# Products with V in pairs of key tiles, probabilities by causal width, and four pieces of set-up moved

## The chip, the cores and the metric

The kernel runs on one core of a Trainium2 chip. The metric is the device time of one execution in microseconds (us); the kernel before took 978.47 us in the median of 3 runs (972.98 to 980.7).

## The reference

The input x has 4 batches of 512 positions with 512 features. One transformer layer with the norm behind each half is computed, in float32:

```python
# attention: 32 query heads, 8 key/value heads, head size 16, groups of 4 query heads
q, k, v = x @ Wq.T, x @ Wk.T, x @ Wv.T          # then rope on q and k
logits = einsum('bhqd,bhkd->bhqk', q, k) / 4     # masked causally
out = einsum('bhqk,bhkd->bhqd', softmax(logits), v)
x = layernorm(x + out @ Wo.T)
# feed-forward, 1792 wide; every weight is base + mean|w - base| * sign(w - base)
x = layernorm(x + (silu(x @ W1.T) * (x @ W3.T)) @ W2.T)
```

## The kernel before, in words

**Prologue (to 34.8 us).** x of batch 0 and the projection weights are loaded and split into a high and a low part (fp32r). PE projects three tiles of 128 rows: all keys, and two tiles of queries (`FIRST`). `first_tile` ropes each on DVE, and ACT and DVE in turn split it into three bf16 parts; SP copies the parts, 16 rows at a time, into the stacked operands `Ks` and `Qs` (6 DMAs a tile). A product of stacked operands (96 rows) gives logits at fp32 precision. `wo` lands in the tail of `Qs`.

**Attention (34.8 to 490 us): sections of 8 steps.** Section b handles batch b. One step belongs to each of the 8 groups of 4 heads, and in a step every engine walks 11 units, n = 0 to 10. In step st PE interleaves three groups (`section` of the tensor block):

- `pass1` of group st: logits of 128 queries against their causal keys, U1 = 4x128, 2x256, 2x256, four of 384 and four of 512 columns. DVE reduces each to row maxima (`maxima`, one custom instruction and a read of the accumulator per head). The logits lie in 2 banks, so pass1 of unit n waits until DVE has finished unit n-2.
- `pass2` of group st-2: the transposed logits, 128 keys against the causal queries (U2: 512, 384, 256 and 128 columns for key tiles t = 0 to 3), with the negative maxima as three more rows of `Qs` (DMA `Qs<-mT`) and a product with `mkw` for the mask. ACT takes the exponential of each into `Pt` (`exp_unit`), out of 3 banks.
- `pv`: the product of `Pt` with V, where V is the fixed operand, 32 columns wide (16 of V, and ones that give the denominator), and 4 heads lie beside each other in the array. `Pt` has two buffers for the four key tiles. PE issues pv(t=0) behind unit 6 and pv(t=1) behind unit 9 of the group's own pass2 step, pv(t=2) and pv(t=3) behind units 0 and 2 of the step after.

Beside these, steps 0, 1, 2, 4, 5 and 6 project one tile of this batch or the next one (`PROJECT`, 12 products of 512 columns at units 3, 5, 7, 8). DVE ropes it at units 9, 10 and 0 of the next step (`rope_products`), POOL and ACT split it, SP stacks it. Steps 4 to 7 of a later section project the output of the batch before (`project_out`), which DVE adds to x in y (`add_out`, `statistics`). `o_copy` takes the product with V out of its bank into `Oe` at unit 4 of ACT; pv(t=0) of the next group waits for it. POOL and ACT also sum |w - base| for the feed-forward coefficients (two chunks a step, DMA `co<-wall`, `diff`, `abs_sum`) in steps 0 to 6 of sections 0 to 2.

All these places are written by hand and are the same in every section; each engine and each DMA queue (SP's alone here) works in order. In section 0, step 1 DVE also splits `wo`: `woH[:, k]` and `woL[:, k]` behind units 2, 4, 6 and 8. The normal x of the four batches (`y<-x`, 1 MB each) is loaded in steps 4 to 7 of section 0. `SPLIT_X` places DVE's high parts of the next batch's transposed x. A last section without pass1 ends the groups 30 and 31 and turns y.

**Feed-forward (490 to 980 us).** 14 weight tiles in pairs, 4 batches each; PE is busy all the time. The change doesn't touch it.

## Time and profile before

| | |
|---|---|
| median of 3 runs | 978.47 us |
| lowest, highest | 972.98, 980.7 us |
| span of the profiled execution | 980.3 us |
| the profiled execution's own time | 980.7 us |
| PE busy | 897.7 us |
| DVE, ACT, POOL busy | 713.0, 346.3, 271.0 us |
| prologue, attention, feed-forward | to 34.8, to 490, to 980 us |

The profile is one execution, taken by the hardware profiler. Its page gives busy time by engine and, in 40 slices of 24.5 us, the busy tenths of each engine, the granted clock of PE and the DMA traffic. The trace behind it can be asked for the instructions in order of time, for what ended each idle stretch, and for busy time in chosen stretches. PE's matmuls are pipelined: a product of 512 columns is shown 0.39 us long and the next starts 0.23 us after it, so times of PE are best read from start to start. The first product of unit 0 of pass1 (4 of 128 columns) marks where a step begins: 34.78, 44.02, 58.08, 74.09, ... and 455.29 for the 32nd.

### The profile page before, as it was taken

What the parts mean: (1) busy time and instruction counts of PE and PEld (TensorE: products, weight loads), DVE (VectorE), ACT (ScalarE), POOL (GpSimd) and SP (SyncE); (2) the same over time, 40 slices, a digit from 0 to 9 for tenths busy, and PEclk for the clock granted to TensorE, in tenths of its full rate; (3) what the DMA queues carried; (4) which work ended last, traced back from release to release, by engine and by line L of the source; (5) the groups of instructions that cost most, each with busy time, mean ns of one, the idle gap of its engine ahead of it and who ended that gap; (6) DMA issues with size and microseconds to landing.
All of it is one profiled execution on the core that took longest, in us unless ns stands there. A gap on an engine that the chain in (4) does not pass through costs nothing.

```text
span 980.3 us, 15521 instructions
## 1 busy us (share of the span) xinstructions
PE 897.7 (92%) x5186; PEld 609.7 (62%) x5186; DVE 713.0 (73%) x1875; ACT 346.3 (35%) x673; POOL 271.0 (28%) x334
## 2 busy tenths in 40 slices
PE   4489998799998999899899999999999999999993
PEld 3244444355444545444577888888888888888882
DVE  7677776656776767766559878777877787778776
ACT  3136665655665556654921111111111111111114
POOL 2136435744457442411432110011001100110011
PEclk9669999989997999999999999999999999999997
DMA  6937876745568623520340111011101110110004
GB/s 201 155 95 179 250 194 193 174 125 138 116 192 189 152 74 84 106 67 28 128 162 19 46 65 65 1 64 64 64 0 64 64 64 0 64 64 0 1 1 172
DMA packets 49691, 95.27 MB, mean 97 GB/s; under 512 B 11424, under 2 KB 25760, under 8 KB 48608
## 3 DMA queue, kind: packets, MB, share of 16 engines
q1 hardware_dynamic: 49632, 94.53, 34.9%
q8 instruction: 32, 0.52, 0.2%
q14 instruction: 27, 0.22, 0.1%
HBM read 66.72 MB, written 14.02 MB: 82 GB/s over the span
## 4 chain that ended last, share of the span: by engine, by line
PE 71%; DVE 14%; DMA 4%; issue 4%; SPq 2%; ACT 2%; POOL 1%; ACTq 0%; DVEq 0%; POOLq 0%
PE PS L1001 18%; PE PS L1002 18%; PE PS L1003 18%; PE PS L1100 6%; PE PS L1127 5%; DVE masked L853 5%; PE PS L1117 4%; PE PS L1119 2%; DMA Qs<-parts 2%; SPq L362 1%; DMA o_dram<-Oe 1%; DVE rp L845 1%; DMA xraw<-xt 1%; DVE bnst L879 1%; DVE y L874 1%
## 5 line engine op out<-in xcount | busy, mean ns | idle before, releaser
L853 DVE CUSTOM_DVE_ANT_0 masked<-PS,mkw 128x384 bf16<-128x384 f32 (+3 forms) x512 | 230.8, 486 | 114.5 <-PE PS L1100 111.8
L636 ACT ACTIVATE Pt<-PS 128x512 f32<-128x512 f32 (+1 forms) x352 | 191.4, 562 | 166.0 <-PE PS L1119 145.2
L1001 PE MATMUL PS<-XH,WH 128*128 128x512 f32 x448 | 174.5, 390 | 3.1 <-DVE XL L808 3.1
L1100 PE MATMUL PS<-Ks,Qs 96*128 96x384 bf16 (+3 forms) x512 | 136.2, 319 | 44.6 <-DVE negM L853 29.8
L1002 PE MATMUL PS<-XL,WH 128*128 128x512 f32 x448 | 174.3, 389 | 0.0
L1003 PE MATMUL PS<-XH,WL 128*128 128x512 f32 x448 | 174.3, 389 | 0.0
L588 ACT ACTIVATE sg<-PS 128x512 f32<-128x512 f32 x56 | 33.6, 599 | 369.4 <-PE PS L1003 369.4
L1117 PE MATMUL PS<-Qs,Ks 99*128 99x256 bf16 (+3 forms) x512 | 142.0, 311 | 1.9 <-DMA Qs<-mT 1.2
L752 DVE TENSOR_TENSOR y<-PS,y 128x512 f32<-128x512 f32 x224 | 139.4, 681 | 0.0
L482 POOL TENSOR_TENSOR Wr<-Wr 128x512 f32<-128x512 f32 x42 | 54.1, 1315 | 306.4 <-DMA Wr<-wall 306.4
L1100 PEld LDWEIGHTS PS<-Ks,Qs 96*128 96x128 bf16 x512 | 41.9, 100 | 147.2 <-DVE negM L853 100.0
L1127 PE MATMUL PS<-Pt,V 128*32 128x512 f32 (+3 forms) x1024 | 97.9, 456 | 6.0 <-ACT Oe L643 3.8
L1119 PE MATMUL PS<-idb,mkw 128*128 128x128 bf16 x512 | 101.6, 224 | 0.0
L1001 PEld LDWEIGHTS PS<-XH,WH 128*128 128x128 f32 x448 | 84.1, 188 | 21.3 <-DVE XL L808 3.8
L1003 PEld LDWEIGHTS PS<-XH,WL 128*128 128x128 f32 x448 | 84.1, 188 | 17.4
L1002 PEld LDWEIGHTS PS<-XL,WH 128*128 128x128 f32 x448 | 84.1, 188 | 17.4
L1001 PE MATMUL PS<-WH,hH 128*128 128x512 f32 x224 | 87.5, 390 | 0.2 <-POOL hL L567 0.2
L1002 PE MATMUL PS<-WL,hH 128*128 128x512 f32 x224 | 87.2, 389 | 0.0
L1003 PE MATMUL PS<-WH,hL 128*128 128x512 f32 x224 | 87.2, 389 | 0.0
L741 DVE TENSOR_TENSOR hf<-PS,hb 128x512 f32<-128x512 f32 x53 | 36.7, 692 | 66.2 <-PE PS L1003 66.1
L515 POOL TENSOR_TENSOR co<-co 128x512 f32<-128x512 f32 x42 | 53.9, 1283 | 64.8 <-DMA co<-wall 64.7
L1119 PEld LDWEIGHTS PS<-idb,mkw 128*128 128x128 bf16 x512 | 51.8, 101 | 25.2 <-issue 3.7
(107 smaller groups left out, 1230.0 us busy)
## 6 DMA issues: line engine op xcount, KB each, us to landing
co<-wall SPq DMA_DIRECT2D x42, 512.0 KB, 5.4
Wr<-wall SPq DMA_DIRECT2D x42, 512.0 KB, 4.9
Qs<-parts SPq DMA_DIRECT2D x90, 128.0 KB, 3.9
o_dram<-Oe SPq DMA_DIRECT2D x32, 256.0 KB, 3.3
Oc<-o_dram SPq DMA_DIRECT2D x16, 256.0 KB
y<-x SPq DMA_DIRECT2D x4, 1024.0 KB, 8.4
Inv<-inv_dram SPq DMA_DIRECT2D x16, 256.0 KB
xraw<-xt SPq DMA_DIRECT2D x14, 256.0 KB, 4.4
```

What stands on the lines that cost most here:

```text
L482: pool.tensor_tensor(w[:, 0], w[:, 0], w[:, 1], ALU.subtract).then_inc(w_diff, 1)
L515: pool.tensor_tensor(co[:, c % 2, 0], co[:, c % 2, 0], co[:, c % 2, 1], ALU.subtract).then_inc(co_diff, 1)
L636: act.activation(Pt[:, t % 2, h:h + m, P * t:S], PS[:, BANKS_P2[(g[0] * NU + n) % 3], 0:m * w].rearrange("p (m w) -> p m w", m=m), ACT.Exp ...
L752: dve.tensor_tensor(yt, PS[:, BANK_Y + t, :], yt, ALU.add).then_inc(y_free, 1)
L853: least = dve.tensor_tensor_reduce(masked[:, (g[0] * NU + n) % 2, i * w:(i + 1) * w], bank, mkw[:, S - w:S], -1.0, -MASKED, ALU.add, ALU.m ...
L1001: pe.matmul(dst, stH, moH, start=(k == 0), stop=False)
L1002: pe.matmul(dst, stH, moL, start=False, stop=False)
L1003: return pe.matmul(dst, stL, moH, start=False, stop=(k == n - 1))
L1100: last = pe.matmul(bank[:, i * w:(i + 1) * w], Qs[0:ROWS, GH * g[1] + h0 + i, P * t:P * (t + 1)], Ks[0:ROWS, g[1], 0:w], start=True, stop= ...
L1117: pe.matmul(bank[:, i * w:(i + 1) * w], Ks[0:ROWS + 3, g[1], P * t:P * (t + 1)], Qs[0:ROWS + 3, GH * g[1] + h0 + i, P * t:S], start=True, ...
L1119: last = pe.matmul(bank[:, i * w:i * w + P], mk, idb[:], start=False, stop=True)
L1127: last = pe.matmul(PS[32 * h:32 * (h + 1), BANK_O, P * t:S], V[:, t, g[1], :], Pt[:, t % 2, h, P * t:S], start=(t == 0), stop=(t == QT - 1 ...
```

## The change

1. `pv` takes a pair of key tiles: pair 0 (t = 0, 1) behind unit 10 of the group's own pass2 step (`PV_EARLY = 10`), pair 1 (t = 2, 3) behind unit 1 of the next (`PV_LATE = 1`). `Pt` becomes four buffers, each as wide as its key tile's causal queries (20 KB a partition instead of 16), and ACT waits for a free buffer only at t = 0 and t = 2.
2. `co`, the coefficients' buffer, is laid into the last quarter of y. So x of batch 3 is loaded in step 0 of section 3, behind the last coefficient; x of batches 0 to 2 in steps 5 to 7 of section 0.
3. `wo` lands in `Oc`. ACT takes its high parts and POOL its low ones in step 0 of section 0; DVE no longer does.
4. The first three tiles are interleaved on DVE (`first_tiles`), the second in the buffer `xraw`; ACT's queue issues three of the second tile's six DMAs.
5. `SPLIT_X`: the high parts of chunks 2 and 3 move from step 3, units 9 and 10, to step 4, units 0 and 1.

The other new constants name places that are the same as before.

```diff
+OUT_AT = {7: (0,), 9: (1,), 10: (2, 3)}
+PV_LATE, PV_EARLY = 1, 10
-SPLIT_X = {(2, 10): (0, 1), (3, 9): (2,), (3, 10): (3,)}
+SPLIT_X = {(2, 10): (0, 1), (4, 0): (2,), (4, 1): (3,)}
...
-                co = sb1("co", [P, 2, 2, 512], F32)
-                Pt = sb1("Pt", [P, 2, GH, S], F32)
+                Pt_all = sb1("Pt", [P, GH * sum(S - P * t for t in range(QT))], F32)
...
+            co = y[:, (B - 1) * QT:, :].rearrange("p (c w) s -> p c w s", c=2)
...
-                            if not sec.prev and st >= NKV - B:
-                                n = st - (NKV - B)
+                            if not sec.prev and st > NKV - B:
+                                n = st - (NKV - B) - 1
                                 sp.dma_start(y[:, QT * n:QT * (n + 1), :], x[n]).then_inc(xn_in, 16)
+                            if sec.cur and not sec.nxt and st == 0:
+                                sp.wait_ge(co_abs, 3 * NCO + 2)
+                                sp.dma_start(y[:, (B - 1) * QT:, :], x[B - 1]).then_inc(xn_late, 16)
...
+                            if not sec.prev and st == 0:
+                                for k in range(KT):
+                                    pool.wait_ge(wo_high, k + 1)
+                                    pool.tensor_tensor(woL[:, k], raw_o[:, k], woH[:, k].bitcast(F32), ALU.subtract
+                                                       ).then_inc(wo_split, 1)
...
+                            if not sec.prev and st == 0:
+                                act.wait_ge(wo_in, 16)
+                                for k in range(KT):
+                                    act.activation(woH[:, k], raw_o[:, k], ACT.Copy).then_inc(wo_high, 1)
...
-                        if h == 0:
-                            act.wait_ge(pv_done, g[0] * QT + t + 1)
+                        if h == 0 and t % 2 == 0:
+                            act.wait_ge(pv_done, g[0] * 2 + t // 2 + 1)
...
+                        if n == 1:
+                            for part, done in ((1, mid_out), (2, lo_out)):
+                                act.wait_ge(done, n + 1)
+                                for m in range(6):
+                                    if Q_PARTS[m] == part:
+                                        act.dma_start(Qs[HD * m:HD * (m + 1), 0:8, :], first_parts(n)[:, part, :]
+                                                      ).then_inc(q_in[0], 16)
...
+                    def first_tiles():
+                        for i in range(3):
+                            first_product(0, i)
+                        first_add(0)
+                        for n in range(len(FIRST)):
+                            nxt = n + 1 < len(FIRST)
+                            if nxt:
+                                first_product(n + 1, 0)
+                            first_rest(n)
+                            if nxt:
+                                first_product(n + 1, 1)
+                            first_low(n)
+                            if nxt:
+                                first_product(n + 1, 2)
+                                first_add(n + 1)
...
-                                if not sec.prev and st == 1 and n in (2, 4, 6, 8):
...
-                                    a = link(dve.tensor_copy(woH[:, k], raw_o[:, k]))
-                                    dve.wait_ge(chain, a)
-                                    dve.tensor_tensor(woL[:, k], raw_o[:, k], woH[:, k].bitcast(F32), ALU.subtract
-                                                      ).then_inc(wsplit, 1)
...
-                    def pv(g, t):
-                        if t == 0:
+                    def pv(g, pair):
+                        if pair == 0:
                             pe.wait_ge(o_out, g[0] + 1)
-                        pe.wait_ge(exped, g[0] * NU + LAST2[t] + 4)
-                        for h in range(GH):
+                        pe.wait_ge(exped, g[0] * NU + LAST2[2 * pair + 1] + 4)
+                        for t in (2 * pair, 2 * pair + 1):
+                            for h in range(GH):
...
-                                if n == 0 and g3:
-                                    pv(g3, 2)
-                                if n == 2 and g3:
-                                    pv(g3, 3)
+                                if n == PV_LATE and g3:
+                                    pv(g3, 1)
...
-                                if n == 6 and g2:
+                                if n == PV_EARLY and g2:
                                     pv(g2, 0)
-                                if n == 9 and g2:
-                                    pv(g2, 1)
```

How the products with V move on PE, at the end of a step and the start of the next (line 1127 before and 1198 after is pv; 1100 and 1170 pass1; 1117, 1119 and 1187, 1189 pass2). Before:

```order
L1127 MATMUL PS<-Pt,V 32x384 x4
L1100 MATMUL PS<-Ks,Qs 128x512
L1117 MATMUL PS<-Qs,Ks 128x128
...
L1119 MATMUL PS<-idb,mkw 128x128
L1100 MATMUL PS<-Ks,Qs 128x128 x4
L1117 MATMUL PS<-Qs,Ks 128x512
L1119 MATMUL PS<-idb,mkw 128x128
L1127 MATMUL PS<-Pt,V 32x256 x4
L1100 MATMUL PS<-Ks,Qs 128x256 x2
```

And of the change:

```order
L1170 MATMUL PS<-Ks,Qs 128x512
...
L1189 MATMUL PS<-idb,mkw 128x128
L1198 MATMUL PS<-Pt,V 32x512 x4
L1198 MATMUL PS<-Pt,V 32x384 x4
L1170 MATMUL PS<-Ks,Qs 128x128 x4
L1187 MATMUL PS<-Qs,Ks 128x512
L1189 MATMUL PS<-idb,mkw 128x128
L1170 MATMUL PS<-Ks,Qs 128x256 x2
L1187 MATMUL PS<-Qs,Ks 128x512
L1189 MATMUL PS<-idb,mkw 128x128
L1198 MATMUL PS<-Pt,V 32x256 x4
L1198 MATMUL PS<-Pt,V 32x128 x4
```

The two wide products stand as one block ahead of the next step's first pass1, and the two narrow ones as one block behind unit 1; none is left among units 2 to 9.

DVE in step 1 of section 0 (L853 before, L900 after: maxima; L861, L908: max_copy), from unit 2 on. Before:

```order
L853 ISA masked,negM<-PS,mkw 128x256
L853 ISA negM 128x1
L947 CAST woH<-Qs 128x512
L949 TENSOR_TENSOR woL<-Qs,woH 128x512
L853 ISA masked,negM<-PS,mkw 128x384
L853 ISA negM 128x1
L861 COPY mT<-PS 48x128
L853 ISA masked,negM<-PS,mkw 128x384
```

And of the change:

```order
L900 ISA masked,negM<-PS,mkw 128x256
L900 ISA negM 128x1
L900 ISA masked,negM<-PS,mkw 128x384
L900 ISA negM 128x1
L908 COPY mT<-PS 48x128
L900 ISA masked,negM<-PS,mkw 128x384
```

The split of wo is gone from between the maxima.

## Rows read from the trace of the kernel before

**Rows 1.** The page: granted clock in 40 slices; groups by line (busy, mean | idle before).

```profile
PEclk9669999989997999999999999999999999999997
L853 DVE CUSTOM_DVE_ANT_0 masked<-PS,mkw 128x384 bf16<-128x384 f32 (+3 forms) x512 | 230.8, 486 | 114.5 <-PE PS L1100 111.8
```

**Rows 2.** Busy by engine in single steps (length, PE PEld DVE ACT POOL, PEclk, DMA, GB/s).

```profile
34.78:44.02 9.24, 8.01 (x28) 4.34 (x29) 6.53 (x31) 0.41 (x1) 1.28 (x1) 0.66 0.95 174
44.02:58.08 14.06, 9.69 (x34) 5.06 (x35) 13.64 (x43) 2.48 (x8) 4.90 (x7) 0.64 0.60 189
98.98:111.64 12.66, 11.83 (x96) 6.02 (x94) 9.64 (x38) 8.65 (x18) 6.90 (x9) 1.00 0.74 224
177.88:190.86 12.98, 9.81 (x89) 4.42 (x86) 9.13 (x38) 8.83 (x19) 8.99 (x11) 1.00 0.73 166
190.86:210.59 19.73, 17.85 (x108) 9.40 (x106) 10.89 (x40) 9.43 (x20) 10.67 (x16) 0.83 0.55 168
210.59:226.38 15.79, 15.00 (x107) 8.08 (x106) 10.87 (x40) 8.71 (x18) 6.89 (x10) 1.00 0.59 122
292.35:308.32 15.97, 13.51 (x88) 5.69 (x86) 11.19 (x40) 8.94 (x19) 10.47 (x12) 0.68 0.82 188
404.62:416.58 11.96, 9.82 (x89) 4.42 (x87) 8.72 (x37) 7.66 (x15) 5.23 (x8) 1.00 0.52 105
470.00:490.60 20.60, 18.07 (x181) 10.63 (x173) 11.41 (x19) 19.84 (x42) 8.99 (x8) 1.00 0.35 126
```

**Rows 3.** PE in order of time, around products with V (start, length).

```profile
261.90 0.22 PE L1119 MATMUL PS<-idb,mkw 128*128 128x128 bf16 x1
262.05 1.07 PE L1127 MATMUL PS<-Pt,V 128*32 128x512 f32 x8
263.05 0.39 PE L1100 MATMUL PS<-Ks,Qs 96*128 96x512 bf16 x1
...
269.98 0.42 PE L1127 MATMUL PS<-Pt,V 128*32 128x128 f32 x8
270.33 0.34 PE L1100 MATMUL PS<-Ks,Qs 96*128 96x384 bf16 x1
```

**Rows 4.** PE's weight loads in order of time, at the first of these products.

```profile
262.05 0.16 PEld L1127 LDWEIGHTS PS<-Pt,V 128*32 128x32 f32 x8 [0.21 <-issue]
```

**Rows 5.** PE in order of time: idle before units 2 and 3, and before pv(t=0).

```profile
101.15 0.39 PE L1100 MATMUL PS<-Ks,Qs 96*128 96x256 bf16 x2 [0.33 <-DVE negM L853]
102.67 0.34 PE L1100 MATMUL PS<-Ks,Qs 96*128 96x384 bf16 x1 [0.50 <-DVE negM L853]
...
411.87 1.06 PE L1127 MATMUL PS<-Pt,V 128*32 128x512 f32 x8 [1.23 <-ACT Oe L643]
```

**Rows 6.** Waits of the whole span (us in total, times, longest).

```profile
PE PS L1127 <- ACT Oe L643: 3.8, 3, 1.6
```

**Rows 7.** DVE in order of time: units 10, 0 and 1 across a step's start.

```profile
404.36 0.69 DVE L853 CUSTOM_DVE_ANT_0 masked<-PS,mkw 128x512 bf16<-128x512 f32 x1
404.97 0.08 DVE L853 DVE_READ_ACCUMULATOR2_ANT negM<- 128x1 f32 x1
405.09 0.69 DVE L843 TENSOR_TENSOR rp<-PS,sn 64x512 f32<-64x512 f32 x1
405.80 0.29 DVE L853 CUSTOM_DVE_ANT_0 masked<-PS,mkw 128x128 bf16<-128x128 f32 x1
...
406.76 0.69 DVE L845 TENSOR_TENSOR rp<-PS,sn 64x512 f32<-64x512 f32 x1
407.48 0.42 DVE L853 CUSTOM_DVE_ANT_0 masked<-PS,mkw 128x256 bf16<-128x256 f32 x1
```

**Rows 8.** DVE in order of time, wo's split in step 1 of section 0.

```profile
47.31 0.43 DVE L947 CAST woH<-Qs 128x512 fp32r<-128x512 f32 x1
47.77 1.68 DVE L949 TENSOR_TENSOR woL<-Qs,woH 128x512 fp32r<-128x512 f32 x1
49.37 0.55 DVE L853 CUSTOM_DVE_ANT_0 masked<-PS,mkw 128x384 bf16<-128x384 f32 x1
49.85 0.08 DVE L853 DVE_READ_ACCUMULATOR2_ANT negM<- 128x1 f32 x1
```

**Rows 9.** POOL in order of time, its first coefficient difference.

```profile
42.30 1.28 POOL L515 TENSOR_TENSOR co<-co 128x512 f32<-128x512 f32 x1 [29.79 <-DMA co<-wall]
```

**Rows 10.** Busy by engine, two stretches of the prologue (columns as in rows 2).

```profile
22.00:24.00 2.00, 0.00 (x0) 0.00 (x0) 1.95 (x3) 0.00 (x0) 0.00 (x0) 0.98 1.15 115
...
32.00:34.00 2.00, 0.00 (x0) 0.00 (x0) 0.66 (x1) 0.00 (x0) 0.00 (x0) 0.50 1.14 117
```

**Rows 11.** SP in order of time, the second tile's six DMAs.

```profile
24.80 3.79 SPq L362 DMA_DIRECT2D Qs<-masked x6
```

**Rows 12.** PE in order of time, the first pass1, and the stall of 193.46.

```profile
34.78 1.03 PE L1100 MATMUL PS<-Ks,Qs 96*128 96x128 bf16 x6 [14.03 <-DMA Qs<-masked]
...
193.46 0.39 PE L1100 MATMUL PS<-Ks,Qs 96*128 96x256 bf16 x2 [1.37 <-DVE negM L853]
```

**Rows 13.** Waits between 190 and 211 us (columns as in rows 6).

```profile
DVE xH L833 <- DMA xraw<-xt: 2.5, 1, 2.5
```

More of the change, by code:

```diff
@@ L460, in _ @@
                         for part in range(3):
-                            stacks(tile, 0, r, part)
+                            if r != 1 or part == 0:
+                                stacks(tile, 0, r, part)
                     sections(Run(sp, section))
@@ L988, in _ @@
                     dve.wait_ge(xsplit, KT)
[L989 to L990 removed]
+                    first_tiles()
                     sections(Run(dve, section))
```

129 lines of the change are left out of this document (79 added, 50 removed).

## The prediction

> **What bounds the kernel now.** I read the page first. PE is busy 92% of the span, and all of it from 500 us on, where nothing changes; the granted clock is low in early slices [rows 1]. So the question is what sets the pace of the attention part, and there I took busy time step by step, from one first product of pass1 to the next. A step that projects takes 12.66 us, with PE 11.83 us busy and DVE 9.64, ACT 8.65, POOL 6.90; one that projects the output too takes 15.79 us with PE at 15.00 [rows 2]. PE is the bound there, with 0.8 us of idle time a step. Step 3 of each section projects nothing and still takes 11.96 to 15.97 us, with PE only 9.8 us busy where the clock is full [rows 2]: it is set by waits, and in 5 steps (step 3 four times, step 7 of section 0) the reader is to see room.
>
> Which waits: PE's order of time shows them at the start of a step, 0.33 us ahead of unit 2 and 0.50 us ahead of unit 3, each for DVE's maxima, and in three steps up to 1.6 us ahead of pv(t=0), for ACT's copy of the group before [rows 5, 6]. The first is a pile on DVE. At the end of a step it has the rope products between the maxima: behind a step's start at 404.62 it is still at unit 10 and gets to unit 1 at 407.48, 2.9 us later [rows 7]. DVE as a whole has slack (it waits 111.8 us for pass1 in all [rows 1]); only this place is crowded.
>
> **What a product with V costs.** The masking product starts at 261.90, and one of its size passes in 0.06 us; pv(t=0) starts 0.15 us after it, so 0.09 us are lost. It then holds PE for 1.00 us with 512 columns, and the one with 128 columns for 0.35 us [rows 3]. The slope between them is 0.65 us over 384 columns, 0.217 for 128, so 0.87 of the 1.00 is streaming and 0.13 fixed. A block of these products costs 0.22 us beside its streaming, and there are 128 blocks: 28 us. The change makes 64 of them.
>
> **The terms**, against the profiled execution (980.7 us, span 980.3; 2.2 us above the median).
>
> 1. *64 seams become seams inside a pair.* Bounds: nothing is saved if a seam inside costs the same; 64 x 0.22 = 14 us if it costs nothing. Within a block the second four products of a head follow the first four with no gap visible in the 1.00 us [rows 3], which is nearest to a seam of the new kind; so I take 0.16 us each, 10 us. The Trainium skill ("TensorE: Matmul & The Clock Gate", section "The mechanism") speaks against it: weight loads overlap running products only where the row groups differ, and here all four heads use all rows. The trace shows the 8 loads of a block recorded within 0.16 us ahead of it [rows 4]; by that rule this term would be 64 x (0.22 - 0.16) = 4 us.
>
> 2. *The crowd at a step's start.* Pair 0 stands 1.75 us long (1.00 + 0.78 for the two widths, less the seam) between unit 10 and the next unit 0. DVE uses it to end unit 10 and the rope product. Counted from pass1 of unit 10: DVE ends unit 10 and the rope product at 1.9 us (a maximum over 512 columns 0.61 us from start to start, a rope product 0.7 [rows 7]); unit 0's pass1 is done at 2.8 instead of 1.1; maxima, the third rope product and unit 1's maxima end at 5.1. PE with pair 1 behind unit 1 (0.9 us) reaches unit 3 at 4.8. So 0.3 to 0.4 us of the 0.83 are left. Some 14 steps project without an output product: 14 x 0.45 = 6 us. In the 12 steps with output products, six of them (0.23 us each, 1.4 us) already stand behind unit 10 and give DVE that time, so I take 0.
>
> 3. *Steps 3 (and step 7 of section 0).* The wait for ACT's copy (1.23 us in [rows 5]) goes: pair 0 comes at unit 10, the copy at unit 4. PE's work falls to 9.4 us. But between units 3 and 9 no product with V is left, PE needs 3.3 us there and DVE's maxima 4.4 (four of 0.48 [rows 8] and four of 0.61), so DVE sets that stretch, and ACT with 8.8 us of work [rows 2] and 1.2 us of gap while pair 0 runs comes to 10. I take 10.2 us a step instead of 12.0 to 13.0, beyond term 1 some 1.6 us: 5 x 1.6 = 8 us.
>
> 4. *wo off DVE.* The step from 44.02 to 58.08 is DVE's: 13.64 of 14.06 us busy [rows 2]. Four times a copy and a subtraction stand in it; the first takes from 47.31 to 49.37, 2.06 us [rows 8], the second as long, the two last 1.1 each, 6.3 us in all. What is left is 7.8 us of DVE, and PE at the low clock needs its 9.7. So 4.4 us. ACT's four copies (0.63 each) and POOL's four subtractions (1.3 each) take their place before 42.30, while POOL waits 29.79 us for the coefficients' first load [rows 9]: nothing. If that cover were gone it would delay POOL by 5 us, once.
>
> 5. *The first tiles.* DVE's order brings the second tile's three parts 1.5 us earlier, and ACT issues three DMAs that cost SP 0.6 us each (3.79 us for six [rows 11]). But the DMA engines move 115 GB/s from 22 us on and still 117 at 32 us [rows 10], and the 12 copies of 128 KB of two tiles fill 13 us at that rate; pass1 starts when the last lands, at 34.78 [rows 12]. Between 0 (the rate binds) and 3.3 us (the issues bind) I take 0.5. The Trainium skill ("DMA: Bandwidth & Descriptors", section "Issuing engines are not separate DMA queues") has transfers of both queues share the same 16 engines, with only issuing time saved; by it the term is 0.
>
> 6. *Stalls and clock.* The step 190.86 to 210.59 took 19.73 us, its neighbour of the same content 15.79. DVE waited 2.5 us for x's third chunk, PE idled 1.37 us behind it [rows 12, 13], and the step's mean clock of 0.83 makes 6.7 us at 1.2 GHz [rows 2]. The high part now comes two units later, plus pair 0: the chunk should be there. In the step from 292.35 the clock was low too (0.68), 15.97 us instead of 11.96 [rows 2], behind 1.5 us of idle time at the step's start. Both together are 8 us; other drops can come in their place, so I count 5.
>
> 7. *What it costs.* The last section is ACT's (19.84 of 20.60 us busy [rows 2]), and there exp of the next group waits for the whole of pair 0: 1 us, twice. x of batch 3 goes in a step with 0.52 of DMA share, nothing; x of batches 0 to 2 leaves one step of section 0, nothing. Sum -2.
>
> Sum: 10 + 6 + 8 + 4.4 + 0.5 + 5 - 2 = 32 us, which is 949 from 980.7, and 947 against the median. As the terms partly share the same idle time I forecast **950 us**, 28 below the median.
>
> **The rivals.**
>
> *A. Seam or DVE take the gain.* The seam inside a pair costs what one between blocks does, and DVE's order replaces PE's slack: terms 1 and 2 go, 16 us. That gives 966. For it: DVE has 9.6 of 12.7 us in a step, and pass1 has only two banks. Against: the gap behind the second unit is DVE's to use. 14%. Where only the weight loads show in a seam (term 1 at 4 us), it is 956, inside the forecast.
>
> *B. The coefficients' stream binds sections 0 to 2.* POOL has 9.0 to 10.7 us of work in steps 3 and 4 of sections 1 and 2, DMA share is 0.7 to 0.8, and ACT's sums wait in order ahead of exponentials. Then steps of 24 stay as long as they are and only term 4, half of 6 and section 3 gain, 14 us: 964. For it: the shares [rows 2]. Against: POOL is 55% busy in the step from 98.98 and ACT 68%. 14%.
>
> *C. The clock stays up.* In 8 steps, from the one at 34.78 (0.66) to the one at 292.35 (0.68), the mean clock is below 1 [rows 2]; by clock and length that is 50 us at 1.2 GHz, at half speed. With the pile gone half of it could go beyond term 6, 12 us more: 938. 18%.
>
> *D. Slower.* With products with V gone from units 2 to 9, PE waits a little for DVE at each unit, and the clock falls in most steps instead of in eight places. A drop cost 4 us in the step at 292.35, 2 us where PE has slack. In 24 more steps, 48 us, less the 26 of the other terms: 22 slower, 1000 us. It decides from some 13 drops more on. For it: the low clock follows idle time of 1 to 2 us in the trace. Against: PE stays over 90% busy in steps that project. 4%.
>
> *E. Nothing.* The pairs only move idle time and the other steps' drops come back elsewhere: 5 us, 973. 5%.
>
> The forecast has 45%, from 942 to 958 us. **The numbers:** 8 in 10 is 932 to 968, which takes in A, B and C and leaves out D and E. A measurement of this kernel tells 1% (10 us) from no change. Faster by over 1% is below 968.7: the forecast, C, and most of A and B, 0.87. Within 1%: 0.09. Slower: 0.04.
>
> **What would show it.** Steps that project: 11.6 to 11.9 us instead of 12.66, with at most 0.4 us of idle time before unit 3. Two products with V in a row that hold PE 1.65 to 1.75 us (term 1 at 10), or 1.8 and more (rule or rival A). Step 3 at 10 to 10.5 us, with DVE waits at units 5 to 9 and none for Oe. The step from 44 us at 9 to 10 us. The first pass1 at 34 to 34.8 us. No wait of DVE for xraw. Step 4 of section 1 near 15.5. The feed-forward part as long as before, 490 us. Wrong it would be if the 1.75 us without pass1 show up as DVE idle time and come back as PE idle time at units 5 to 9 in steps that project, or if the clock is below 0.95 in more than ten steps.

## The result

The changed kernel took 967.49 us (median of 5 runs, 965.01 to 967.86), the kernel before 977.39 us beside it (972.98 to 980.7). The ratio is 0.9901, 95% interval 0.9874 to 0.9927: 10 us faster, where 28 were forecast. The profiled execution of the changed kernel took 965.1 us, 2.4 below its median, and that of before 3.3 above its own, so the two spans (980.3 and 963.3) lie 17.0 us apart. Differences of steps below come from these two executions and add up to 17.0, not to 10.

From the page of the changed kernel: busy time, granted clock, and the groups of pass1 and of the products with V (busy, mean ns | idle before).

```profile
PE 883.6 (92%) x5186; PEld 618.0 (64%) x5186; DVE 700.2 (73%) x1867; ACT 346.2 (36%) x677; POOL 274.6 (29%) x338
...
PEclk9689999899989999899999999999999999999997
...
L1170 PE MATMUL PS<-Ks,Qs 96*128 96x384 bf16 (+3 forms) x512 | 133.2, 314 | 44.3 <-DVE negM L900 29.4
...
L1198 PE MATMUL PS<-Pt,V 128*32 128x512 f32 (+3 forms) x1024 | 87.2, 461 | 0.0
```

PE's idle time before the products with V is gone (0.0; before, ACT's copy made 3.8 us of it [rows 6]). Their busy time is 87.2 us, 97.9 before. The granted clock has its low slices in other places than in [rows 1], and still has them.

Step by step (us from one first product of pass1 to the next; section, step):

| step | before | after | forecast |
|---|---|---|---|
| 0,1 (wo) | 14.06 | 9.62 | 9.7 |
| 0,5 and 0,6, each | 12.66 | 11.67 | 11.6 to 11.9 |
| 0,7 | 12.43 | 12.33 | 10.2 |
| 1,2, 2,2, 3,2, each | 12.66 | 11.67 | 11.6 to 11.9 |
| 0,3 | 12.42 | 10.19 | 10.2 |
| 1,3 | 12.98 | **16.35** | 10.2 |
| 2,3 | 15.98 | **15.44** | 10.2 |
| 3,3 | 11.95 | **14.56** | 10.2 |
| 1,4 | 19.73 | 14.60 | near 15.5 |
| 1,5, 1,6, 2,5, 2,6, each | 15.78 | 15.55 | 15.5 |
| last section | 35.3 | 39.3 | 37.3 |

The last section is counted from the last group's first pass1 to the last product with V. Step 3 of section 0 does what was forecast. The same step of sections 1 to 3 takes 46.35 us in the three together instead of 30.6, and 5.4 more than before. These 15.7 us are most of what is missing.

**What ended last there.** The chain of waits of the changed kernel between 383 and 398 us (step 3 of section 3 begins at 383.3), in order of time: start, length, what.

```profile
379.22 3.89 DMA o_dram<-Oe
383.11 0.02 issue
383.13 0.66 SPq L468
383.79 0.04 issue
383.83 0.62 SPq L469
384.46 0.04 issue
384.50 4.74 DMA Qs<-parts
389.24 0.02 issue
389.26 0.03 ACT parts L660
```

For ten microseconds nothing on an engine is in the chain. SP stores the numerators (Oe) of the group before, waits 3.9 us for the landing, loads Oc (L468) and the denominators (L469), and only then, being one queue in order, issues the last of a tile's six stack transfers. The engines stop on the two ends of it. DVE, ACT and PE of the changed kernel in order of time:

```profile
388.93 0.35 DVE L1015 RECIPROCAL inv<-den 128x32 f32<-128x32 f32 x1 [0.95 <-DMA den<-o_dram]
```
```profile
389.26 0.63 ACT L660 ACTIVATE parts<-rp 128x512 bf16<-128x512 f32 x1 [1.75 <-DMA Qs<-parts]
```
```profile
389.76 0.39 PE L1170 MATMUL PS<-Ks,Qs 96*128 96x512 bf16 x1 [1.17 <-DVE negM L900]
...
394.74 3.21 PE L1198 MATMUL PS<-Pt,V 128*32 128x512 f32 x16
```

DVE has maxima queued behind the reciprocal, ACT has exponentials queued behind its high part. PE idles, and some microseconds later pair 0 lasts 3.21 us where it lasts 1.71 elsewhere: from 391.5 to 397.9 us the granted clock is 0.50, the lower level of 1.2 GHz. Two steps of the changed kernel side by side, busy time by engine (PE, PEld, DVE, ACT, POOL), granted clock, DMA share, GB/s:

```profile
371.70:383.30 11.60, 11.21 (x96) 6.29 (x93) 9.49 (x37) 7.41 (x14) 5.25 (x6) 1.00 0.50 105
383.30:397.90 14.60, 12.55 (x90) 5.58 (x87) 8.30 (x36) 7.53 (x15) 5.99 (x10) 0.78 0.61 109
```

The sixteen DMA engines are at 0.61 and 109 GB/s, so in section 3 what binds is the length of the chain, not the rate. In the same step of sections 1 and 2, which also load coefficients and x, they are at 0.82 and 0.83, and there the rate may have a part (experiment 5).

The waits are the smaller part of the lost time. PE is busy 12.5 to 12.6 us in each of the three steps, where the same products take 9.5 at the full clock (experiment 4). So some 3.1 us a step, 9 of the 15.7, are the lower clock that set in behind the idle stretch, and the rest is idle time. Over the whole span the two waits are 10.3 and 7.1 us (2.8 and 3.0 before):

```profile
L660 ACT ACTIVATE parts<-rp 128x512 bf16<-128x512 f32 x19 | 11.9, 624 | 16.9 <-DMA Qs<-parts 7.1 <-DVE rp L949 6.2 <-DMA Ks<-parts 3.6
...
L1015 DVE RECIPROCAL inv<-den 128x32 f32<-128x32 f32 x16 | 5.5, 344 | 10.3 <-DMA den<-o_dram 10.3
```

The trace of before had the sign of it. In step 3 of section 3 the last stack transfer is issued at 405.52, 0.9 us behind the step's start, and ACT's high part waits for it already:

```profile
410.32 0.63 ACT L624 ACTIVATE parts<-rp 128x512 bf16<-128x512 f32 x1 [0.76 <-DMA Qs<-parts]
```

That is 5.7 us into the step at unit 3, nearly on time only because the step was slow. A step of 10 us wants it a microsecond earlier (4.6 us into the step, in experiment 4 below), and step 2, 1 us shorter now, starts the chain later against it.

### The profile page after: what moved, and what is told of

The parts are those of the page before. It is cut to its first block, busy times and chain, and to the rows that moved or that the text cites. A ratio compares the mean times of both kernels' runs of the same rounds, so it can differ in the third digit from the quotient of the medians.

```text
span 963.3 us, 15456 instructions
## 1 busy us (share of the span) xinstructions
PE 883.6 (92%) x5186; PEld 618.0 (64%) x5186; DVE 700.2 (73%) x1867; ACT 346.2 (36%) x677; POOL 274.6 (29%) x338
## 3 DMA queue, kind: packets, MB, share of 16 engines
HBM read 66.72 MB, written 14.02 MB: 84 GB/s over the span
## 4 chain that ended last, share of the span: by engine, by line
PE 72%; DVE 13%; DMA 5%; issue 4%; ACT 3%; POOL 2%; SPq 2%; ACTq 0%; DVEq 0%; POOLq 0%
PE PS L1071 19%; PE PS L1072 18%; PE PS L1073 18%; PE PS L1170 5%; PE PS L1198 5%; DVE masked L900 5%; PE PS L1187 4%; PE PS L1189 2%; DMA Qs<-parts 2%; DMA o_dram<-Oe 1%; DMA Qs<-masked 1%; DVE bnst L926 1%; DVE y L921 1%; DVE rp L892 1%; ACT Pt L672 1%
## 5 line engine op out<-in xcount | busy, mean ns | idle before, releaser
L900 DVE CUSTOM_DVE_ANT_0 masked<-PS,mkw 128x384 bf16<-128x384 f32 (+3 forms) x512 | 228.3, 485 | 108.6 <-PE PS L1170 107.5
L1170 PE MATMUL PS<-Ks,Qs 96*128 96x384 bf16 (+3 forms) x512 | 133.2, 314 | 44.3 <-DVE negM L900 29.4
L1198 PE MATMUL PS<-Pt,V 128*32 128x512 f32 (+3 forms) x1024 | 87.2, 461 | 0.0
L1073 PE MATMUL PS<-WH,hL 128*128 128x512 f32 x224 | 87.2, 389 | 0.0
L1072 PE MATMUL PS<-WL,hH 128*128 128x512 f32 x224 | 87.2, 389 | 0.0
L546 POOL TENSOR_TENSOR y<-y 128x512 f32<-128x512 f32 x42 | 53.6, 1278 | 44.2 <-DMA y<-wall 44.0
```

The costliest lines, as they stand in the source:

```text
L546: pool.tensor_tensor(co[:, c % 2, 0], co[:, c % 2, 0], co[:, c % 2, 1], ALU.subtract).then_inc(co_diff, 1)
L900: least = dve.tensor_tensor_reduce(masked[:, (g[0] * NU + n) % 2, i * w:(i + 1) * w], bank, mkw[:, S - w:S], -1.0, -MASKED, ALU.add, ALU.m ...
L1072: pe.matmul(dst, stH, moL, start=False, stop=False)
L1073: return pe.matmul(dst, stL, moH, start=False, stop=(k == n - 1))
L1170: last = pe.matmul(bank[:, i * w:(i + 1) * w], Qs[0:ROWS, GH * g[1] + h0 + i, P * t:P * (t + 1)], Ks[0:ROWS, g[1], 0:w], start=True, stop= ...
L1198: last = pe.matmul(PS[32 * h:32 * (h + 1), BANK_O, P * t:S], V[:, t, g[1], :], Pt[t][:, h, :], start=(t == 0), stop=(t == QT - 1), tile_po ...
```

## The experiments

Theory M: the chain that begins with the Oe copy sets step 3 of sections 1 to 3, by its waits and by the lower clock behind them; what the pairs of products give elsewhere is lost to it. Rival R: these steps are long from what the change itself does there (pairs at units 1 and 10, DVE bound between). In all experiments the ratio is to the kernel before, run on the same chip, with its 95% interval. The lengths of steps come from one profiled execution of each kernel.

**1. The reciprocal later** (DVE's unit 6 instead of 4)

```diff
-ADD_AT, STAT_AT, MAX_AT, DEN_AT = 1, 2, 3, 4
+ADD_AT, STAT_AT, MAX_AT, DEN_AT = 1, 2, 3, 6
```

> The changed kernel, with DVE's reciprocal of the denominators behind unit 6 instead of unit 4. Theory M (a chain of copies on SP's queue binds step 3: the denominators come 0.95 to 2.0 us after DVE wants them, and ACT's high part waits 1.7 to 3.1 us for the last stacking copy): the wait for the denominators goes, ACT's stays, so step 3 of sections 1 to 3 loses 0 to 1.5 us each and the kernel stands at 964 to 967 us. Rival R (DVE's own pace with two banks between units 3 and 9, with no product with V there to cover it, binds step 3): nothing moves, 967 us, and step 3 still takes 14.5 us or more.

Measured: 963.46 us (961.76 to 968.15), ratio 0.9893 (0.9845 to 0.9940), which is not to be told from the changed kernel's 0.9901; span 960.0. Steps 3 are 14.26, 15.63 and 13.10, DVE's wait for den falls from 10.3 to 5.0 us, ACT's for the stacks stays at 6.5. Half of one wait was taken, and 1.1 us on average from each step (2.1, -0.2 and 1.5); the other end of the same chain still holds them.

**2. ACT's high part later** (units 5 and 8 instead of 3 and 7)

```diff
-O_COPY, O_HIGH, R_HIGH, R_MID = 4, 6, 3, 7
+O_COPY, O_HIGH, R_HIGH, R_MID = 4, 6, 5, 8
```

> The changed kernel, with ACT's high part behind unit 5 instead of 3 and its middle part behind unit 8 instead of 7. Theory M: ACT's wait for the stacking copy, which holds up the exponentials behind it, shrinks from 1.7 to 3.1 us to 0 to 1.5; step 3 of sections 1 to 3 falls to 12 to 14 us; 960 to 965 us. Rival R: step 3 stays at 14.5 us or more, 967 us or, as the middle part comes later, slightly slower.

Measured: 972.78 us (969.64 to 976.99), ratio 0.9989 (0.9964 to 1.0013). Steps 3 are 13.07, 14.02 and 15.11, but the two parts are now late for POOL (its wait for the high part grows from 31.8 us over the span to 61.0): steps 4 of sections 1 and 2 grow from 14.60 to 16.67 and 16.74. Expected were 960 to 965 us. It is a cure of the place that made the kernel slower than the changed one.

**3. Both**

```diff
-O_COPY, O_HIGH, R_HIGH, R_MID = 4, 6, 3, 7
-ADD_AT, STAT_AT, MAX_AT, DEN_AT = 1, 2, 3, 4
+O_COPY, O_HIGH, R_HIGH, R_MID = 4, 6, 5, 8
+ADD_AT, STAT_AT, MAX_AT, DEN_AT = 1, 2, 3, 6
```

> Both moves of the two kernels before this one: reciprocal behind unit 6, high part behind 5, middle part behind 8. Theory M: with both waits short the idle time of PE that precedes the low clock goes, step 3 of sections 1 to 3 falls from 14.6 to 16.4 us to 10.5 to 12, and the kernel to 954 to 960 us. Rival R: step 3 at 14.5 us or more, 965 to 968 us.

Measured: 969.79 us (966.79 to 974.84), ratio 0.9962 (0.9937 to 0.9987). Steps 3: 13.17, 12.35 and 11.32. In section 3, neither edit alone brought it under 13.1 and both gave 11.3: the two waits stand side by side. Steps 4 cost 17.51 and 17.74, as in experiment 2, and so the whole missed the expected 954 to 960.

**4. The chain itself shorter.** The Oe copy at unit 2 (pair 1 is done behind unit 1 now, so it can), and its store ahead of the maxima's transfer on SP. No operation is added or removed.

```diff
-O_COPY, O_HIGH, R_HIGH, R_MID = 4, 6, 3, 7
+O_COPY, O_HIGH, R_HIGH, R_MID = 2, 6, 3, 7
...
+                            g = sec.behind(st, 3)
+                            if g:
+                                hold(sp, o_out, g[0] + 2, passed)
+                                sp.dma_start(o_dram[...], Oe[:]).then_inc(o_kept, 16)
                             m = sec.use("max", st)
...
-                            (the same store, from behind the first three stack transfers)
```

> The changed kernel with the chain of copies started earlier instead of its ends moved: ACT copies the product with V behind unit 2 instead of 4, and SP stores it ahead of the maxima's copy and of the stacking copies, some 4 us earlier. Theory M: denominators and the last stacking copy land before they are wanted, step 3 of sections 1 to 3 takes 10 to 11 us and the kernel 950 to 958 us. Rival R: step 3 at 14.5 us or more, 965 to 968 us. If SP's wait for the store holds up the maxima's copy, pass2's first unit waits and steps grow; then it is slower than 967.

Measured: 963.16 us (957.67 to 964.96), ratio 0.9855 (0.9804 to 0.9906). Steps 3: **11.31, 11.12 and 10.06**, 13.9 us less in the three than in the changed kernel. Their granted clock is 1.00, and PE is busy 9.5 us in each instead of 12.6, which is 9.3 of the 13.9. In section 3 (to compare with the second row of the pair above):

```profile
387.30:397.30 10.00, 9.42 (x89) 4.63 (x85) 7.98 (x36) 7.34 (x15) 4.99 (x6) 1.00 0.62 119
```

The DMA share is as before, 0.62. Nothing of the pairs was touched, so R alone does not make these steps long, and M stands; that the pairs' places have a part in it experiment 8 shows. But 950 to 958 us were expected. By the ratios the kernel gained 0.5% over the changed one, with intervals that overlap, and its profiled execution is no shorter (spans 963.2 and 963.3): step 4 went to 17.26 in section 1 and 20.19 in section 2. SP, POOL and ACT of this kernel in order of time, in the latter:

```profile
291.86 0.66 SPq L483 DMA_DIRECT2D Inv<-inv_dram  x1
292.56 0.93 SPq L379 DMA_DIRECT2D y<-wall  x2
```
```profile
297.47 1.27 POOL L546 TENSOR_TENSOR y<-y 128x512 f32<-128x512 f32 x1 [4.47 <-DMA y<-wall]
298.70 1.27 POOL L576 TENSOR_TENSOR Oc<-Oc,Inv 128x512 f32<-128x512 f32 x1
```
```profile
300.00 0.63 ACT L722 ACTIVATE OH<-Oc 128x512 fp32r<-128x512 f32 x1 [4.89 <-POOL Oc L576]
```

The next wait in order on SP: the broadcast of Inv waits for the store of the inverted denominators (issued at 285.14, landed at 291.79), the coefficients' transfers stand behind it, POOL waits 4.5 us for them with the division behind, ACT 4.9 us for the division with the exponentials behind.

**5. The coefficients ahead of Inv.** Experiment 4, and the two transfers of a step issued ahead of the broadcast of the step before.

```diff
-                            if sec.nxt and st < NCO // 2:
-                                load_co(b, 2 * st)
-                                load_co(b, 2 * st + 1)
+                            if sec.nxt and st == 0:
+                                load_co(b, 0)
+                                load_co(b, 1)
...
+                            if sec.nxt and st + 1 < NCO // 2:
+                                load_co(b, 2 * st + 2)
+                                load_co(b, 2 * st + 3)
                             t = sec.tile(st, 4)
                             if t:
                                 hold(sp, o_norm, t[0] + 1, passed)
```

> The kernel with the shortened chain of the numerators (the Oe copy at unit 2, its store ahead of the maxima's transfer) and, beyond that, the coefficients' two transfers of a step issued ahead of the broadcast of Inv of the step before instead of behind it. Theory (in that kernel step 4 of sections 1 and 2 took 17.3 and 20.2 us, since SP held the coefficients' transfers behind its wait for the denominators' store, POOL waited 4.5 us for them with the division queued behind, ACT 4.9 us for the division, and the exponentials stood behind ACT's copy): step 4 back to 14.6 to 15.5 us in both sections, steps 3 stay at 10 to 11.5, the whole 953 to 958 us. Rival (the sixteen queues carry nearly all they can from step 2 to step 4, so another order only moves the lateness to another transfer): step 3 and step 4 together keep 28 us and more, the whole 960 to 965.

Measured: **955.51 us** (954.21 to 959.13, 4 runs), ratio 0.9825 (0.9781 to 0.9870); in a second comparison 958.20 (956.45 to 961.57, 6 runs), ratio 0.9818 (0.9776 to 0.9859), whose expectation was:

> x_co once more, nothing changed: 953 to 959 us; step 3 of sections 1 to 3 near 11.3, 10.9 and 10.1 us. The last section (from the last group's first product to the last product with V; 36.2 us in the execution profiled before, 39.3 in the changed kernel, 35.3 before the change) somewhere between 36 and 39, since stretches at the lower clock fell into it in one and not in the other.

It beats both kernels, the one before by 1.8% and the changed one, by the ratios, by 0.8%; from experiment 4 (0.9855) the ratios do not tell it. Steps 4 are 17.43 and 16.21 in one execution, 14.59 and 17.87 in the other, against an expected 15.5 at most; steps 3 are 11.27 and 10.88, then 14.61 and 11.16. The sum of the two steps in section 1 is 28.7 and 29.2. So the rival (lateness moves on to the next transfer) holds in part: 28 us and more stay in section 1 (27.1 and 29.0 in section 2), but not in section 3, which loads no coefficients (10.07 + 11.74).

The 14.61 us need a word, as the chain is short here. ACT of the second execution, step 3 of section 1, in order of time:

```profile
170.90 0.63 ACT L663 ACTIVATE parts<-rp 128x512 bf16<-128x512 f32 x1 [2.13 <-DMA Qs<-parts]
```

The stack transfer is still late in this section, where the DMA share of the step is 0.88 to 0.98. In the six profiled executions with the short chain and the same pairs (experiments 4 to 7 and 12) step 3 of section 1 took 11.31 and 11.27 us where this wait was 1.5 and 1.4, and the clock stayed at 1.00; it took 14.2 to 15.9 us where the wait was 1.8 to 2.4, and the clock fell to 0.72 to 0.80. So the shorter chain freed sections 2 and 3 (10.9 to 11.3 and 10.1 us in all six), and section 1 only in part.

**6. DVE's split of x later as well**, on experiment 5.

```diff
-SPLIT_X = {(2, 10): (0, 1), (4, 0): (2,), (4, 1): (3,)}
+SPLIT_X = {(2, 10): (0, 1), (4, 2): (2,), (4, 4): (3,)}
```

> As the one before, and DVE's high part of the chunks 2 and 3 of x at units 2 and 4 of step 4, not 0 and 1. Theory (DVE stood 1.5 and 0.7 us for these two transfers at the head of step 4 with the maxima queued behind): another 1 to 2 us in step 4 of each of sections 0 to 2, the whole 949 to 955 us. Rival (the queues are full, see above): no difference from the one before.

Measured: 957.61 us (955.90 to 964.37), ratio 0.9851 (0.9794 to 0.9908). No gain, as its rival had it: the steps 3 and 4 of section 1 are 14.75 and 14.10, those of section 2 11.24 and 19.03.

**7. ACT's high part of the divided tile later**, on experiment 5.

```diff
-O_COPY, O_HIGH, R_HIGH, R_MID = 2, 6, 3, 7
+O_COPY, O_HIGH, R_HIGH, R_MID = 2, 9, 3, 7
```

> x_co with ACT's high part of the divided tile at unit 9, not 6. Theory (in x_co ACT stood 4.5 and 3.6 us at unit 6 of step 4 of sections 1 and 2 for POOL's division, with the exponentials queued behind): these two steps from 17.4 and 16.2 to 14.5 to 15.5 us, the whole 951 to 954. Rival (the same lateness meets POOL and its next operations, or the clock falls elsewhere): 955 to 958.

Measured: 958.79 us (953.02 to 961.57), ratio 0.9834 (0.9800 to 0.9867). The two steps 4 are 14.82 and 15.22, as expected. The whole is not better: step 3 of section 1 is 14.21, and steps 7 of sections 1 and 2 take 16.74 and 15.25, where experiment 5 had 13.8 each in one execution and 15.3 each in the other.

**8. The pairs undone, all else kept.** The products with V one key tile at a time at the old four places, in four buffers (`pv` again takes one key tile a call).

```diff
-                                if n == PV_LATE and g3:
-                                    pv(g3, 1)
+                                if n == 0 and g3:
+                                    pv(g3, 2)
+                                if n == 2 and g3:
+                                    pv(g3, 3)
...
-                                if n == PV_EARLY and g2:
+                                if n == 6 and g2:
                                     pv(g2, 0)
+                                if n == 9 and g2:
+                                    pv(g2, 1)
```

> The changed kernel with the products with V taken back to single key tiles at the four old places; the four probability buffers and all the rest stay. Theory S (each block of 16 products pays about 0.22 us for its own start, 64 blocks less in the pair form, and some 14 us of the gain came from there, 10 by the forecast, while steps 3 of sections 1 to 3 gave back 9 us to the waits for the stacks): 978 to 983 us, about as the kernel before; steps that PE bounds, like step 2 of sections 1 to 3 and steps 5 and 6, 0.9 to 1.0 us longer than in the changed kernel (12.6 where that has 11.67), and step 3 of sections 1 to 3 about as long as in the changed kernel or up to 2 us shorter, as a slower step 2 leaves the chain of transfers more time. Rival (the blocks cost nothing to start; the gain came from the moved work around them): 968 to 971 us, steps 5 and 6 unchanged.

Measured: 968.56 us (967.84 to 970.82), ratio 0.9945 (0.9921 to 0.9969); expected were 978 to 983. The number is the rival's (968 to 971), but not its mechanism, seams that cost nothing and steps 5 and 6 unchanged. Steps 5 and 6 of section 0 and step 2 are 12.66 again, exactly as before the change, so the pairs do give 0.99 us there. But steps 3 are 14.47, 12.89 and 11.97 against 16.35, 15.44 and 14.56: without the pairs the three are 7.0 us shorter, two of them by 2.6, more than the 2 us a step that the theory had allowed. So as long as the chain is long, the pairs and their places do make these steps longer: rival R has a part. And the last section is back at 35.1. The moved work alone is worth 0.55%, some 5 us, and the pairs on top of it 3 to 4 (spans 966.7 and 963.3), though the intervals of the ratios overlap.

**9. The same where the chain is short.** Experiment 5 with the edit of experiment 8, and the changed kernel, unedited, beside it.

> The kernel x_co (shortened chain of the numerators, coefficients' transfers ahead of Inv's broadcast; 955.5 us) with the products with V taken back to single tiles at the old places. Theory (undoing the pairs in the changed kernel cost 1 us only since the waits of step 3 had taken what the pairs gave; where these waits are gone the pairs are worth their whole sum, some 8 to 14 us): 964 to 970 us; steps 2 to 6 of each section about 1 us longer each, step 3 11.3 to 13. Rival (pairs give nothing net wherever they stand, since a step that the block of products leaves sooner meets the next transfer sooner): 954 to 959 us.

> The changed kernel once more, beside the three next ones on the same chip: 964 to 970 us, 0.99 of the kernel before. Step 3 of sections 1 to 3 14.5 to 16.5 us again if the chain of transfers behind the numerators' copy sets it; if those lengths were an accident of one execution, two of the three under 13.

Measured: with single tiles 966.99 us (966.14 to 969.54), ratio 0.9924 (0.9897 to 0.9951); with pairs 0.9825 and 0.9818. **The pairs, with their places, are worth 1.0%, 10 us, once the chain is short**, and some 0.4% in the changed kernel, within the noise. The changed kernel again: 965.35 us (962.44 to 970.16), ratio 0.9909 (0.9877 to 0.9942), with steps 3 of 15.33, 15.43 and 14.70, so their length is no accident of one execution. Step 1 of section 1, though, took 17.65 us instead of 14.97: it differs between executions of one kernel.

**10. wo back on DVE**

```diff
-                                for k in range(KT):
-                                    act.activation(woH[:, k], raw_o[:, k], ACT.Copy).then_inc(wo_high, 1)
...
-                                    pool.tensor_tensor(woL[:, k], raw_o[:, k], woH[:, k].bitcast(F32), ALU.subtract
...
+                                if not sec.prev and st == 1 and n in (2, 4, 6, 8):
+                                    k = n // 2 - 1
+                                    a = link(dve.tensor_copy(woH[:, k], raw_o[:, k]))
+                                    dve.wait_ge(chain, a)
+                                    dve.tensor_tensor(woL[:, k], raw_o[:, k], woH[:, k].bitcast(F32), ALU.subtract
```

> The changed kernel with wo split on DVE again, in step 1 of section 0, as before. Theory (DVE bounded that step and its eight operations were its length): step 1 of section 0 from 9.6 to about 14 us, the whole 970 to 972.5 us. Rival (something else had lengthened that step, the coefficients' transfer for instance): step 1 under 11 us, the whole 966.5 to 969.

Measured: 968.32 us (964.83 to 974.84), ratio 0.9946 (0.9920 to 0.9972). The step is 12.82 us instead of 9.62, where near 14 were expected, and step 7 of that section 1.4 longer; spans 966.6 and 963.3. Some 3 to 4 us by the medians and spans, though the intervals of the ratios overlap; 970 to 972.5 were expected. The rival's step under 11 us did not come.

**11. Pair 0 one unit earlier**, on experiment 7.

```diff
-PV_LATE, PV_EARLY = 1, 10
+PV_LATE, PV_EARLY = 1, 9
```

> The one before, and pair 0 of each group at unit 9, not 10. Theory L (in the last section DVE bounds units 5 to 9, PE has no product with V left there to fill its waits since the pairs stand at units 1 and 10, is busy 2.2 of 4 us, and the clock falls just as pair 0 comes): one unit earlier fills little, 0 to 1 us less in the last section, other steps the same or up to 0.3 us longer where pair 0 waits for its exponentials; the whole within 2 us of the one before. Rival (pair 0 was late for the exponentials of the next group, which wait for its buffers): the last section 2 to 4 us shorter.

Measured: 969.01 us (964.26 to 974.15), ratio 0.9947 (0.9922 to 0.9973), 10 us worse than experiment 7 where at most 2 were expected. Steps 5 and 6 of section 0 and step 2 of sections 1 to 3 take 12.41 us, not 11.67. DVE of this kernel, unit 10 of step 2 of section 3, in order of time:

```profile
389.56 0.69 DVE L903 CUSTOM_DVE_ANT_0 masked<-PS,mkw 128x512 bf16<-128x512 f32 x1 [1.00 <-PE PS L1173]
```

With the 1.64 us block ahead of unit 10 DVE runs dry for 1.00 us. Behind unit 10 it has that unit's maxima and a rope product to do meanwhile. These five steps are 3.7 of the 9.6 us between the two profiled executions. The largest other differences are step 3 of section 2 (16.49 us against 10.94, with a clock of 0.69) and the last section (3.1 us); whether the place of the block caused them was not tested. In a step the place gives back 0.74 us of the 0.99 that the pairs had gained.

**12. Single tiles in the last section alone**, on experiment 5 (`one` is `pv` for a single key tile).

```diff
+                                end = not sec.cur or (not sec.nxt and st == NKV - 1)
+                                if end and g3 and n in (0, 2):
+                                    one(g3, 2 + n // 2)
-                                if n == PV_LATE and g3:
+                                if n == PV_LATE and g3 and not end:
                                     pv(g3, 1)
...
+                                if end and g2 and n in (6, 9):
+                                    one(g2, n // 3 - 2)
-                                if n == PV_EARLY and g2:
+                                if n == PV_EARLY and g2 and not end:
                                     pv(g2, 0)
```

> x_co with single tiles at the four old places in the last section alone (the step of the last group and the steps behind it), pairs everywhere else. Theory L (the pairs' place starves PE there, between units 5 and 9, and the clock falls): the last section 34.5 to 35.5 us, the whole 1 to 3 us below x_co_again. Rival (the last section is longer for late transfers): the last section as in x_co_again or 0.5 us longer for the four seams, the whole equal.

Measured: 957.89 us (953.62 to 959.88), ratio 0.9804 (0.9762 to 0.9846): no difference from 958.20 that this can tell. The last section is 35.58 us against 36.23. So the pairs' place costs 0.65 us there, by one execution of each; of the 4 us in the changed kernel the greater part is something else. Windows of the last section, first of the changed kernel:

```profile
443.00:447.00 4.00, 2.20 (x14) 1.21 (x14) 3.92 (x16) 1.89 (x5) 1.22 (x2) 0.90 0.21 73
447.00:451.00 4.00, 4.00 (x30) 1.74 (x29) 2.03 (x7) 2.60 (x4) 2.27 (x5) 0.68 0.50 172
...
467.00:471.00 4.00, 2.62 (x22) 2.28 (x23) 3.92 (x7) 4.00 (x10) 1.35 (x1) 0.88 0.38 135
471.00:475.00 4.00, 4.00 (x40) 1.88 (x38) 3.93 (x6) 1.70 (x4) 1.40 (x1) 0.69 0.02 4
```

and of experiment 5's second run:

```profile
439.60:443.60 4.00, 2.75 (x26) 1.65 (x30) 3.93 (x15) 1.71 (x4) 1.22 (x2) 1.00 0.10 29
443.60:447.60 4.00, 4.00 (x45) 1.78 (x42) 1.27 (x5) 3.62 (x7) 2.47 (x5) 1.00 0.83 289
```

DVE bounds the middle of the step in both (3.9 of 4 us busy), PE idles in both, 1.80 and 1.25 us, and the clock fell in the first only.

## Why the prediction was right or wrong

**Term 1, 64 seams at 0.16 us: the mechanism right, the size too small.** PE, section 2 step 5 of the changed kernel, in order of time:

```profile
316.32 0.22 PE L1189 MATMUL PS<-idb,mkw 128*128 128x128 bf16 x1
316.47 1.71 PE L1198 MATMUL PS<-Pt,V 128*32 128x512 f32 x16
318.11 0.50 PE L1071 MATMUL PS<-woH,OH 128*128 128x512 f32 x1
```

From 316.47 to 318.11 pair 0 holds PE 1.64 us, where one of its two blocks alone held 1.00 [rows 3]. From block start to the next other product, a group's products with V take 2.43 us in that step (1.64 + 0.79). The four blocks of the kernel before take 1.00 + 0.78 + 0.57 + 0.35 = 2.70 where nothing waits behind them (3.03 in the same step, 0.33 of it a wait behind the last). With the 0.09 us ahead of each block, gone twice, that is 0.22 a seam: a seam inside a pair costs nothing that can be seen, and the bound of 14 us was nearer than the 10 taken. Not all of it became time: steps with output products lost 0.23 us, where two seams are 0.45. Experiment 9 puts terms 1 and 2 together at 1.0%, 10 us, where the prediction had 16. The rule of the Trainium skill ("TensorE: Matmul & The Clock Gate", section "The mechanism"), by which the eight loads of a seam would not hide and the term be 4 us, is not borne out here. Already in [rows 4] the eight loads stand in the first 0.16 us of the block and not ahead of it, and in the changed kernel those of the second key tile are recorded while the block runs:

```profile
316.92 0.13 PEld L1198 LDWEIGHTS PS<-Pt,V 128*32 128x32 f32 x4 [0.30 <-issue]
317.35 0.13 PEld L1198 LDWEIGHTS PS<-Pt,V 128*32 128x32 f32 x4 [0.30 <-issue]
```

**Term 2, the crowd at a step's start: right.** Projecting steps take 11.67 (11.6 to 11.9 were named), and the idle time ahead of units 2 and 3, 0.83 us before, is what was worked out, 0.3 to 0.4 us; PE of the changed kernel:

```profile
374.60 0.34 PE L1170 MATMUL PS<-Ks,Qs 96*128 96x384 bf16 x1 [0.39 <-DVE negM L900]
```

In steps with output products term 2 took nothing, and PE's idle time even grew, from 0.79 us to 0.93 in step 5 of section 2.

**Term 3, step 3 at 10.2 us: this is the step that failed.** The engines' side of it was right: 10.19 in section 0, and 10.06 in section 3 of experiment 4. It was read from the engines alone. The sentence "DVE sets that stretch, and ACT ... comes to 10" left out the queue that is no engine: SP's, with a store, its landing, two loads and the last stack transfer in order, 10 us from 379.2 to 389.2. In sections 1 to 3 the steps took 15.45 us on average instead of 10.2; of the 15.7 us in the three, some 6 are PE's idle time behind these waits and some 9 the lower clock that followed it (0.79, 0.78 and 0.78 in the three steps). In step 7 of section 0 (12.33, forecast 10.2) DVE's rope product waited for POOL's last part:

```profile
DVE rp L888 <- POOL parts L537: 2.9, 1, 2.9
```

It is 10.18 us long in the single-tile kernel of experiment 9, so room was there, too.

**Term 4, wo off DVE: right.** 14.06 to 9.62 us in the trace, 4.4. Undone alone it costs some 3 to 4 us.

**Term 5, first tiles: small, and not to be told from nothing.** The first pass1 is at 34.34, 0.44 us earlier, near the 0.5 taken. But in the fifteen profiled executions with this prologue it stands anywhere between 33.6 and 34.8, and the kernel before has one, at 34.78. The Trainium skill's rule on shared engines ("DMA: Bandwidth & Descriptors", section "Issuing engines are not separate DMA queues"), by which it would be 0, fits that as well: SP's saved issues did not give the 3.3 us of the upper bound. No run undid this piece alone.

**Term 6, stalls and clock: half right.** Step 4 of section 1 lost 5.1 us, and DVE waits for xraw no more (3.9 us before); `SPLIT_X` alone was not undone. But step 3 of the three sections got waits and low clock of their own (0.78 in the row above for section 3), which the text had named only as "other drops can come in their place".

**Term 7, -2: mis-sized, -4.0**, of which 0.65 for the pairs' place in experiment 12; the same kernel's second profile has 37.7 us there instead of 39.3, with a clock of 0.95 in its first 36 us instead of 0.93. The rest of the term stays open.

**The rivals.** A's number, 966, is near what was measured, by another road: terms 1 and 2, which it left out, did come. That 967.49 still lies within 932 to 968 is luck, as the upper end of that range was there for A and B. B gave 964: steps 5 and 6 of section 0 and step 2 of sections 1 and 2, which it kept as long as before, shortened by 0.99 us each. In step 1 of section 1 the coefficients may bind, which was not tested: POOL waits 10.8 us for them, and the step is 16.9 us long before, 15.0 and 17.7 after in two executions. In step 4 they take their share once the chain is short. C did not come: 6 and 8 of the 31 steps have a clock below 0.95 in the two executions of the changed kernel, 8 before. D's mechanism, the clock falling behind a new wait, came in three steps and the last section instead of in 13 places.

Where the 17.0 us between the two profiled executions lie: the first pass1 0.4; wo's step 4.4; step 3 of section 0 2.2; step 4 of section 1 5.1; the other steps but step 3 13.0 (terms 1 and 2 had 16, those of step 3 and the last section included); step 3 of sections 1 to 3 **-5.4**; the last section -4.0; the feed-forward part 1.3 (489.7 to 488.4). Had step 3 gone as forecast, the sum would be 32.7, against 32 in the prediction. That the two agree so closely is chance in part, as the feed-forward part and the last section differ from the forecast too. As to the medians, 5.7 of the 17 us are the distance of the two profiled executions from them, and 1.4 that span and time lie 0.4 us apart in one execution and 1.8 in the other.

## What to carry to other kernels

Before a step is forecast shorter, follow each transfer that must land in it back through its in-order queue to the engine that starts it, and compare the landing with where the reader will stand then: a wait of 0.76 us on a transfer in a step that is to lose 2 us can be the next bound. Read the rows of waits on DMA for the steps that are to become short, also where they cost nothing yet. And count what follows a wait: here the lower clock behind it cost more than the wait itself. When one wait is moved by delaying its reader, the delay is paid by who waits for that reader; delaying ACT's part made the kernel slower (ratios 0.9989 and 0.9962), and delaying DVE's reciprocal gave little (0.9893). Moving the chain's start earlier, and then taking the unrelated transfer out from behind its waits, gave 0.9855 and 0.9825; of these only the last is clearly better than the changed kernel.

## What was not expected of the hardware

The 16 products of two key tiles hold PE 0.14 us less than two blocks of 8 (1.64 against 1.00 + 0.78), and the weight loads of the second tile, of the same rows as the running products, take no time that shows. A store of 256 KB to memory and its landing took 3.9 us, and the transfer of 128 KB behind it 4.7, in a stretch where the DMA engines were 0.61 busy: a chain of three short transfers lasts as long as a whole step of PE. And two executions that differed by 0.3 us in ACT's wait for a transfer (1.5 us in experiment 4, 1.8 in experiment 7) differed by 2.9 us in the step, as the clock stayed at 1.00 in the one and fell to 0.80 in the other.
